# Four graph layers on one core: the last node stage's weights loaded one stage earlier and split at the start of the third edge stage

## The chip, the core and the metric

The kernel runs on one core of a Trainium2 chip. The metric is device time in microseconds (us) of one execution. Engines are called TensorE (PE), VectorE (DVE), ScalarE (ACT), GpSimd (POOL) and SyncE (SP). SyncE and ScalarE issue plain DMAs, GpSimd the indirect ones (gathers by a list of row numbers). All of them run on the same 16 DMA engines.

## What is computed

Four graph layers over 10,000 nodes of 512 features and 5,000 edges, in float32, each behind a layer norm and a relu and added to its input. The change touches the third layer:

```python
h = jnp.maximum(_layernorm(x, axis=-1), 0.0)
deg = segment_sum(ones, row); dis = rsqrt(deg)          # with self loops
norm = dis[row] * dis[col]
hW = h @ W.T + b
x = x + relu(segment_sum(norm[:, None] * hW[row], col))
```

The fourth layer uses `W_fc` (here `WfT`), `b_gcn` and `b_fc`. A constant vector made from these, `b_gcn @ W_fc.T + b_fc`, is added to all rows in the third layer's node stage already.

## The kernel before

The program is a row of stages, each a block in which every engine has its own instruction stream; between stages all engines meet at a barrier (L104). The three stages that matter here:

- **`layer1_nodes`** (the second node stage, 20 groups of 4 x 128 rows). SyncE loads groups of `x1` from group 4 on, each when VectorE's `summed` says that a buffer is free (the first four groups were loaded in the stage before), and stores `x2`. GpSimd gathers run sums of the edges into `n_G` (L1897, four gathers a group, from three buffers) and adds `beta` (L1906). TensorE adds two terms in PSUM (L2035, L2037), VectorE takes statistics (L1965), weighs (L1975) and sums (L1989), ScalarE normalises and takes roots. GpSimd's gather of group g from 3 on waits for TensorE's last product of group g - 3.
- **`layer2_edges`** (the third edge stage, 40 tiles of 128 edges). GpSimd gathers one tile of `x2` rows after another into `f_X` (L2099); the gather of tile t waits until that of tile t - 4 has landed. VectorE makes `heads` (a helper, L1587), and for each group of four tiles zeroes the first row's scales (`mask`, L2135), which waits for all four gathers of the group. ScalarE normalises (L2109) and rounds to `Yh` (L2124), VectorE takes the rest `Yl` (L2139, called the split of a tile), TensorE sums rows of equal target with `match` into `s` and with `heads` into `c`, VectorE evicts `s` to `f_T` (L2146), and SyncE stores `f_T` to `T2` (L2085) out of four buffers.
- **`layer2_nodes`** (the third node stage) needs the weight `W` as two halves `g_Wh` and `g_Wl`, the bias `g_bias` and the constant `g_const`.

What `layer2_nodes` needs is made in `layer2_edges`, between its tiles. ScalarE issues five loads as tile 4 begins (`load_weights`): `W2nT`, `WfT` and the vector `b_gcn`, `b_fc` spread over all partitions, and the third layer's bias spread likewise. The raw weights and vectors lie in `g_G`, a buffer that the node stage fills with gathers later. At tile 16 ScalarE copies the weight to `g_Wh` (`split_on_act`, L126), VectorE waits for the loads and spreads `b_gcn` over 128 columns (`bgw`, L2158), at tile 18 it takes the rest `g_Wl` (`split_on_dve`, L131) and TensorE multiplies `bgw` with `WfT` (L2182), and at tile 20 VectorE adds `b_fc`. ScalarE also loads the first four groups of `x2` for the node stage, at tiles 16, 20, 24 and 28 (L2119). After its last gather GpSimd clears `g_G` (L2103).

VectorE's order in the tiles of the edge stage is written out by hand:

```python
for t in range(ET):
    if t % GROUP == 0 and t + GROUP < ET:
        mask(t // GROUP + 1)
    ...
    if t + 2 < ET:
        split(t + 2)
    out(t)
```

so that before the first eviction `out(0)` it runs `mask(0)`, `split(0)`, `split(1)`, `mask(1)` and `split(2)`.

Of the kernel before, what the change touches and what calls it, by code (L numbers as in the profile page):

```python
# [57 lines left out]
def over(ap, shape):  # L58
    return ap.broadcast_to(shape)
# [1753 lines left out]

def layer1_nodes(nc, core, a, keep, x1, T1, x2, ahead):

# [9 lines left out]
    stored = [sem(f"n_st{b}") for b in range(RO)]  # L1825
    last_rows = sem("n_lastrows")

    with ExitStack() as st:
# [19 lines left out]
        with nc.Block() as block:  # L1848
            @block.sync
            def _(sp):  # L1850
# [19 lines left out]
                for b in range(RX):  # L1870
                    sp.sem_inc(x_loaded[b], 16)
                for g in range(NG - 1):
                    if g % 2 and g >= 3:
                        store(g - 3)
                        store(g - 2)
                    if g + RX < NG:
                        sp.wait_ge(summed, g + 1)
                        load(g + RX)
# [3 lines left out]
                for b in range(RO):  # L1882
                    sp.wait_ge(stored[b], 16 * (NG // RO - b // 2))
                sp.wait_ge(last_rows, 16 * (GROUP + 3))

            @block.gpsimd
# [153 lines left out]

def layer2_edges(nc, core, a, keep, x2, match, T2, ahead):

# [5 lines left out]
    stored = [sem(f"f_st{b}") for b in range(GROUP)]  # L2048
    w_loaded, w_hi, w_lo, wide, const_ready, const_out, next_loaded = (
        sem("f_" + n) for n in ("w", "whi", "wlo", "wide", "const", "constout", "next"))  # L2050
    RS = 2
    W = XW
    HW = W // 2
    with ExitStack() as st:
# [8 lines left out]
        k = core.ps(st, "f_k_ps", [P, 512])  # L2063
        spare = ahead["G"][:, :, :, :].rearrange("p b j f -> p (b j f)")
        Wraw = spare[:, 0:KF * F].rearrange("p (k n) -> p k n", n=F)
        Wf, bf = spare[:, KF * F:(KF + 1) * F], spare[:, (KF + 1) * F:(KF + 2) * F]
        bgw, bg = spare[:, (KF + 2) * F:(KF + 2) * F + P], spare[:, (KF + 2) * F + P:(KF + 2) * F + P + 1]
        RX = ahead["X"].shape[1]

        def load_weights(act):  # L2070
            act.dma_start(Wraw, a["W2nT"].rearrange("(k p) n -> p k n", p=P)).then_inc(w_loaded, 16)
            act.dma_start(Wf, a["WfT"]).then_inc(w_loaded, 16)
            act.dma_start(bg, a["L3_gnn_b_gcn"].rearrange("(p o) -> p o", o=1)).then_inc(w_loaded, 16)
            act.dma_start(bf, a["L3_gnn_b_fc"].rearrange("(o n) -> o n", o=1).broadcast_to([P, F])).then_inc(w_loaded, 16)
            act.dma_start(ahead["bias"][:, :], a["L2_gnn_b"].rearrange("(o n) -> o n", o=1).broadcast_to([P, F])).then_inc(w_loaded, 16)

# [3 lines left out]
        with nc.Block() as block:  # L2080
# [24 lines left out]
            @block.scalar  # L2105
            def _(act):
                def norm_row(t):
                    act.wait_ge(masked, t // GROUP + 1)
                    act.activation(X[:, t, 0:F], X[:, t, 0:F], ACT.Relu, bias=X[:, t, F + 3:XW],  # L2109
                                   scale=X[:, t, F + 2:F + 3]).then_inc(h_ready, 1)  # L2110

                norm_row(0)
                norm_row(1)
                for t in range(ET):
                    if t == GROUP:
                        load_weights(act)
                    elif t % GROUP == 0 and 0 < t // GROUP - 3 <= RX:
                        g = t // GROUP - 4
                        act.dma_start(ahead["X"][:, g, :, :], group_rows(x2, g, XW)).then_inc(next_loaded, 16)  # L2119
                    if t == 4 * GROUP:  # L2120
                        split_on_act(act, Wraw, ahead["Wh"][:, :, :], w_loaded, 16 * 5, w_hi)
                    act.wait_ge(h_ready, t + 1)
                    act.wait_ge(row_ready, t + 1)
                    act.copy(Yh[:, t % GROUP, :], X[:, t, :]).then_inc(y_hi, 1)  # L2124
                    if t + 2 < ET:
                        norm_row(t + 2)

            @block.vector
            def _(dve):
                def mask(g):  # L2130

                    for j in range(GROUP):
                        dve.wait_ge(x_loaded[j], 16 * (g + 1))
                    own = X[0:1, GROUP * g:GROUP * g + GROUP, F:XW]
                    dve.tensor_scalar(own, own, 0.0, None, ALU.mult).then_inc(masked, 1)  # L2135
# [12 lines left out]
                dve.memset(zeros[:, :], 0.0).then_inc(init, 1)  # L2148
                head_matrix(dve, keep, heads).then_inc(init, 1)
                mask(0)  # L2150
                split(0)
                split(1)
                for t in range(ET):
                    if t % GROUP == 0 and t + GROUP < ET:
                        mask(t // GROUP + 1)
                    if t == 4 * GROUP:
                        dve.wait_ge(w_loaded, 16 * 5)
                        dve.tensor_copy(bgw, over(bg, [P, P])).then_inc(wide, 1)  # L2158
                    elif t == 4 * GROUP + 2:
                        split_on_dve(dve, Wraw, ahead["Wh"][:, :, :], ahead["Wl"][:, :, :], w_hi, 1, w_lo)  # L2160
                    elif t == 5 * GROUP:
                        dve.wait_ge(const_ready, 1)
                        dve.tensor_tensor(ahead["const"][:, :], k[:, :], bf, ALU.add).then_inc(const_out, 1)
                    if t + 2 < ET:
                        split(t + 2)
                    out(t)
# [5 lines left out]
            def _(pe):  # L2172
# [3 lines left out]
                for h in range(2):  # L2176
                    pe.matmul(c[0:ET, h, 0:HW], zeros[:, 0:ET], zeros[:, :], start=True, stop=False)
                for t in range(ET):
                    j, b = t % GROUP, t % RS
                    if t == 4 * GROUP + 2:  # L2180
                        pe.wait_ge(wide, 1)
                        pe.matmul(k[:, :], bgw, Wf, start=True, stop=True).then_inc(const_ready, 1)  # L2182
                    pe.wait_ge(y_lo, t + 1)
# [628 lines left out]
def program(nc, a, out, stop_after=9):  # L2812
    core = Core(nc)
    with core.whole:
# [32 lines left out]
        with ExitStack() as m:  # L2847
# [13 lines left out]
            if stop_after >= 4:  # L2861
                core.run(layer1_nodes, a, keep, x1, T1, x2, ahead)
            after.close()
            if stop_after >= 5:
                right = lambda n, s, d=F32: core.sb(nodes, "g_" + n, s, d, side="right")
                coming = {"X": right("X", [P, 4, GROUP, XW]), "G": right("G", [P, 2, GROUP, F + 2]),
                          "Wh": right("Wh", [P, KF, F], F32R), "Wl": right("Wl", [P, KF, F], F32R),
                          "bias": right("bias", [P, F]), "const": right("const", [P, F])}
                core.run(layer2_edges, a, keep, x2, match, T2, coming)
            if stop_after >= 6:  # L2870
# [65 lines left out]
```

## Time and profile before

| what | us |
|---|---|
| median of three runs | 2680.8 |
| fastest and slowest of the three | 2678.44 and 2684.7 |
| the profiled execution's own time | 2684.97 |
| its span | 2683.2 |
| VectorE's first instruction of the third edge stage | 2115.27 |
| its last instruction there | 2209.35 |
| second node stage, GpSimd's first gather | 1896.93 |

The span is the time from the first to the last record of the profiled execution; all times in the rows below are counted from its start. A row of a timeline gives the start, the duration, the engine, the line, the operation with what it writes and reads and its shape, and in square brackets how long its engine stood idle before it and what ended that.

### The profile page before, as it was taken

Reading aid. Unit: us, or ns where it says so; the run is one execution under the profiler, and the core shown is the slowest. Engines: PE = TensorE matmul, PEld = TensorE weight load, DVE = VectorE, ACT = ScalarE, POOL = GpSimd, SP = SyncE. Lnnn points to the kernel's source line nnn. Section 1 sums busy time; section 2 is a strip of 40 time slices with the busy share of each in tenths; the row PEclk is TensorE's granted clock in tenths of the full one; section 3 lists DMA queues with packets and bytes.
Section 4 is the critical chain, followed back from the end, with each engine's and each line's share of the span. In section 5 each row is a group of like instructions: output and inputs, shape, how many; then the busy total and the mean of one; then the engine's idle time right before and its main releaser. Section 6 shows DMA issues by size and latency. Waiting matters only on the chain. (4 is left out here: it accounts for less than half of the span.)

```text
span 2683.2 us, 39090 instructions
## 1 busy us (share of the span) xinstructions
PE 2366.9 (88%) x13331; PEld 2026.0 (76%) x13331; DVE 1523.1 (57%) x3032; ACT 1065.8 (40%) x1929; POOL 779.1 (29%) x665
## 2 busy tenths in 40 slices
PE   7889999999999899999999959977777368999666
PEld 7878898998889789999999948866333256777555
DVE  6733333232323466666666644449799666778654
ACT  2234333343433433333333326643577353333342
POOL 1001010100100111111111134416688445665575
PEclk9989999999999899999999979989988688999888
DMA  6101010100101323333332233423377584776553
GB/s 220 49 9 60 20 59 20 41 22 15 59 20 59 111 86 127 124 114 120 109 108 103 68 118 103 117 105 118 124 280 262 176 294 156 261 263 235 187 173 124
DMA packets 119715, 323.27 MB, mean 120 GB/s; under 512 B 26268, under 2 KB 39708, under 8 KB 102346
## 3 DMA queue, kind: packets, MB, share of 16 engines
q1 hardware_dynamic: 74962, 221.10, 22.7%
q0 software_dynamic: 41696, 95.08, 11.7%
q10 hardware_dynamic: 2976, 6.07, 0.8%
q8 instruction: 43, 0.70, 0.1%
q14 instruction: 38, 0.31, 0.0%
HBM read 240.62 MB, written 128.49 MB: 138 GB/s over the span
## 5 line engine op out<-in xcount | busy, mean ns | idle before, releaser
L137 PE MATMUL b_y_ps<-W23h,b_Rh 128*128 128x320 f32 x800 | 249.2, 311 | 0.0
L138 PE MATMUL b_y_ps<-W23l,b_Rh 128*128 128x320 f32 x800 | 246.0, 308 | 0.0
L139 PE MATMUL b_y_ps<-W23h,b_Rl 128*128 128x320 f32 x800 | 246.0, 308 | 0.0
L1064 POOL DMA_INDIRECT c_G<-T,c_idx x80 | 83.5, 1044 | 451.4 <-DVE c_U L1168 429.0
L137 PE MATMUL b_hid_ps<-b_hTh,W1h 128*128 128x512 f32 x500 | 201.1, 402 | 7.9 <-ACT b_Rh L668 7.9
L137 PE MATMUL c_u_ps<-W1h,c_hTh 128*128 128x320 f32 x640 | 201.2, 314 | 1.4 <-DVE c_U L1168 1.4
L139 PE MATMUL b_hid_ps<-b_hTh,W1l 128*128 128x512 f32 x500 | 199.9, 400 | 0.0
L138 PE MATMUL b_hid_ps<-b_hTl,W1h 128*128 128x512 f32 x500 | 199.8, 400 | 0.0
L766 DVE TENSOR_TENSOR b_Rl<-b_R,b_Rh 128x512 fp32r<-128x512 f32 x100 | 69.2, 692 | 226.8 <-ACT b_Rh L668 226.8
L138 PE MATMUL c_u_ps<-W1l,c_hTh 128*128 128x320 f32 x640 | 197.7, 309 | 0.0
L139 PE MATMUL c_u_ps<-W1h,c_hTl 128*128 128x320 f32 x640 | 197.7, 309 | 0.0
L608 POOL DMA_INDIRECT b_X<-in_x,b_idx x32 | 32.2, 1008 | 490.8 <-PE b_tp_ps L869 482.3
L137 PE MATMUL c_o_ps<-W1h,c_zh 128*128 128x512 f32 x400 | 162.9, 407 | 0.0
L1101 ACT ACTIVATE c_R<-c_tp_ps,c_b 128x512 f32<-128x512 f32 x100 | 69.0, 690 | 231.5 <-PE c_tp_ps L1255 231.5
L138 PE MATMUL c_o_ps<-W1l,c_zh 128*128 128x512 f32 x400 | 158.0, 395 | 0.0
L139 PE MATMUL c_o_ps<-W1h,c_zl 128*128 128x512 f32 x400 | 157.8, 395 | 0.0
L791 DVE TENSOR_TENSOR b_Yl<-b_y_ps,b_Yh 128x320 fp32r<-128x320 f32 x80 | 39.3, 491 | 202.8 <-ACT b_Yh L680 202.8
L138 PEld LDWEIGHTS b_y_ps<-W23l,b_Rh 128*128 128x128 f32 x800 | 150.1, 188 | 0.5
L137 PEld LDWEIGHTS b_y_ps<-W23h,b_Rh 128*128 128x128 f32 x800 | 150.0, 188 | 0.4
L139 PEld LDWEIGHTS b_y_ps<-W23h,b_Rl 128*128 128x128 f32 x800 | 149.9, 187 | 0.0
L667 ACT ACTIVATE b_R<-b_hid_ps,b 128x512 f32<-128x512 f32 x100 | 68.9, 689 | 184.0 <-PE b_hid_ps L139 173.5
L680 ACT CAST b_Yh<-b_y_ps 128x320 fp32r<-128x320 f32 x80 | 34.1, 427 | 249.4 <-PE b_y_ps L139 249.4
(423 smaller groups left out, 6869.5 us busy)
## 6 DMA issues: line engine op xcount, KB each, us to landing
n_X<-x SPq DMA_DIRECT2D x20, 1028.0 KB, 7.2
x<-c_XB SPq DMA_DIRECT2D x19, 1028.0 KB, 3.9
b_X<-in_x SPq DMA_DIRECT2D x19, 1024.0 KB, 5.2
c_XB<-in_x SPq DMA_DIRECT2D x19, 1024.0 KB, 5.4
x<-g_O SPq DMA_DIRECT2D x19, 1024.0 KB, 3.8
out<-g_B SPq DMA_DIRECT2D x19, 1024.0 KB, 4.8
x<-n_O SPq DMA_DIRECT2D x18, 1032.0 KB, 10.0
g_X<-x SPq DMA_DIRECT2D x16, 1032.0 KB, 6.8
```

The costliest lines, as they stand in the source:

```text
L137: pe.matmul(out, ah, bh, start=first, stop=False)
L138: pe.matmul(out, ah, bl, start=False, stop=False)
L139: return pe.matmul(out, al, bh, start=False, stop=last)
L608: pool.indirect_dma_start(X[:, i // GROUP, i % GROUP, :], None, a["x"][:, :], bass.IndirectOffsetOnAxis(idx[:, i:i + 1], 0), bounds_check= ...
L667: act.activation(R[:, :], hid[:, m % 2, :], ACT.Relu, bias=l0["b1"][:, m:m + 1]).then_inc(relu_ready, 1)
L680: act.copy(Yh[:, t % 2, h * HALF:(h + 1) * HALF], y[:, h, 0:HALF]).then_inc(y_hi, 1)
L766: dve.tensor_tensor(Rl[:, m, :], R[:, :], Rh[:, m, :].bitcast(F32), ALU.subtract).then_inc(hid_lo, 1)
L791: dve.tensor_tensor(Yl[:, t % 2, w], y[:, h, 0:HALF], Yh[:, t % 2, w].bitcast(F32), ALU.subtract).then_inc(y_out[h], 1)
L1064: pool.indirect_dma_start(G[:, i // GROUP, i % GROUP, :], None, T0[:, :], bass.IndirectOffsetOnAxis(idx[:, i:i + 1], 0), bounds_check=ROWS ...
L1101: act.activation(R[:, k % 2, :], tp[:, k % 2, :], ACT.Relu, bias=b3[:, c:c + 1]).then_inc(z_hi, 1)
```

## The change

The five loads go to SyncE, ahead of its loop in `layer1_nodes`. Their tiles (`g_G` and `g_bias`) are allocated before that stage, on the left of the memory and not on its right. In `layer2_edges` ScalarE begins with the copy to `g_Wh`, VectorE runs the spreading and the split of the weight right behind `heads`, TensorE the product ahead of tile 0, and the sum with `b_fc` moves from tile 20 to tile 4. Tiles 0 and 1 get a mask of their own, and the group mask of group 0 covers tiles 2 and 3 alone.

```diff
@@ layer1_nodes
+    w_loaded = sem("n_w")
...
                 for b in range(RX):
                     sp.sem_inc(x_loaded[b], 16)
+                Wraw, Wf, bf, bgw, bg = vectors
+                sp.dma_start(Wraw, a["W2nT"].rearrange("(k p) n -> p k n", p=P)).then_inc(w_loaded, 16)
+                sp.dma_start(Wf, a["WfT"]).then_inc(w_loaded, 16)
+                sp.dma_start(bg, a["L3_gnn_b_gcn"].rearrange("(p o) -> p o", o=1)).then_inc(w_loaded, 16)
+                sp.dma_start(bf, a["L3_gnn_b_fc"].rearrange("(o n) -> o n", o=1).broadcast_to([P, F])).then_inc(w_loaded, 16)
+                sp.dma_start(bias[:, :], a["L2_gnn_b"].rearrange("(o n) -> o n", o=1).broadcast_to([P, F])).then_inc(w_loaded, 16)
                 for g in range(NG - 1):
...
                 sp.wait_ge(last_rows, 16 * (GROUP + 3))
+                sp.wait_ge(w_loaded, 16 * 5)
@@ layer2_edges, scalar
                 def norm_row(t):
-                    act.wait_ge(masked, t // GROUP + 1)
+                    act.wait_ge(masked, t + 1 if t < 2 else t // GROUP + 3)
...
+                act.copy(ahead["Wh"][:, :, :], Wraw).then_inc(w_hi, 1)
                 norm_row(0)
                 norm_row(1)
                 for t in range(ET):
-                    if t == GROUP:
-                        load_weights(act)
-                    elif t % GROUP == 0 and 0 < t // GROUP - 3 <= RX:
+                    if t % GROUP == 0 and 0 < t // GROUP - 3 <= RX:
...
-                    if t == 4 * GROUP:
-                        split_on_act(act, Wraw, ahead["Wh"][:, :, :], w_loaded, 16 * 5, w_hi)
@@ layer2_edges, vector
+                def mask_tile(t):
+                    dve.wait_ge(x_loaded[t], 16)
+                    dve.tensor_scalar(X[0:1, t, F:XW], X[0:1, t, F:XW], 0.0, None, ALU.mult).then_inc(masked, 1)
...
-                    own = X[0:1, GROUP * g:GROUP * g + GROUP, F:XW]
+                    own = X[0:1, GROUP * g + (0 if g else 2):GROUP * g + GROUP, F:XW]
...
                 head_matrix(dve, keep, heads).then_inc(init, 1)
+                dve.tensor_copy(bgw, over(bg, [P, P])).then_inc(wide, 1)
+                split_on_dve(dve, Wraw, ahead["Wh"][:, :, :], ahead["Wl"][:, :, :], w_hi, 1, w_lo)
+                mask_tile(0)
+                mask_tile(1)
+                split(0)
                 mask(0)
-                split(0)
                 split(1)
...
-                    if t == 4 * GROUP:
-                        dve.wait_ge(w_loaded, 16 * 5)
-                        dve.tensor_copy(bgw, over(bg, [P, P])).then_inc(wide, 1)
-                    elif t == 4 * GROUP + 2:
-                        split_on_dve(dve, Wraw, ahead["Wh"][:, :, :], ahead["Wl"][:, :, :], w_hi, 1, w_lo)
-                    elif t == 5 * GROUP:
+                    if t == GROUP:
                         dve.wait_ge(const_ready, 1)
                         dve.tensor_tensor(ahead["const"][:, :], k[:, :], bf, ALU.add).then_inc(const_out, 1)
@@ layer2_edges, tensor
+                pe.wait_ge(wide, 1)
+                pe.matmul(k[:, :], bgw, Wf, start=True, stop=True).then_inc(const_ready, 1)
                 for t in range(ET):
...
-                    if t == 4 * GROUP + 2:
-                        pe.wait_ge(wide, 1)
-                        pe.matmul(k[:, :], bgw, Wf, start=True, stop=True).then_inc(const_ready, 1)
@@ program
+                G, bias = core.sb(m, "g_G", [P, 2, GROUP, F + 2]), core.sb(m, "g_bias", [P, F])
```

## Rows read from the trace of the kernel before

**Rows 1.** Busy time by slice, DMA share and GB/s last; sum of twelve slices, 2135 to 2195.
```profile
2120.00:2125.00 5.00, 0.00 (x0) 0.00 (x0) 0.03 (x1) 0.00 (x0) 3.78 (x5) 0.50 0.74 189
...
2135.00:2140.00 5.00, 2.38 (x16) 1.86 (x16) 1.88 (x5) 1.51 (x3) 1.66 (x2) 1.00 1.00 369
...
2190.00:2195.00 5.00, 4.35 (x23) 3.62 (x23) 2.94 (x6) 2.58 (x5) 2.03 (x2) 0.63 1.02 384
...
sum 60.00, PE 39.93 PEld 31.60 DVE 38.21 ACT 35.98 POOL 29.76; mean PE 3.33 PEld 2.63 DVE 3.18 ACT 3.00 POOL 2.48
```

**Rows 2.** Waits of GpSimd, 2110 to 2215: total us, times, longest.
```profile
POOL f_X L2099 <- DMA f_X<-x,src: 24.0, 14, 3.9
```

**Rows 3.** DMA queues, 2131 to 2146 (15 us): packets, MB, share of 16 engines; q10 is ScalarE's.
```profile
DMA packets 2343, 4.93 MB, mean 328 GB/s; under 512 B 384, under 2 KB 384, under 8 KB 2342
...
q10 hardware_dynamic: 1104, 1.84, 41.0%
```

**Rows 4.** DMA queues and issues, 2146 to 2154 (8 us), with median landing time.
```profile
DMA packets 1116, 2.63 MB, mean 328 GB/s; under 512 B 162, under 2 KB 162, under 8 KB 1116
...
f_X<-x,src POOLq DMA_INDIRECT x5, 5.8
```

**Rows 5.** Start of the third edge stage, by engine timelines; first the gathers' summary (ns min/median/max).
```profile
L2099 POOL DMA_INDIRECT f_X<-x,src x40: 992/998/2219, 2115.9 to 2193.0; - x40
...
2115.46 1.76 DVE L1587 TENSOR_TENSOR f_heads<-heads,dstk 128x1600 fp32r<-128x1600 int32 x1
2115.89 2.22 POOL L2099 DMA_INDIRECT f_X<-x,src  x1 [28.57 <-POOLq L104]
2118.41 1.00 POOL L2099 DMA_INDIRECT f_X<-x,src  x1 [0.30 <-issue]
...
2124.97 0.16 DVE L2135 TENSOR_SCALAR f_X<-f_X 1x16 f32<-1x16 f32 x1 [7.75 <-DMA f_X<-x,src]
2126.22 0.99 POOL L2099 DMA_INDIRECT f_X<-x,src  x1 [0.30 <-DMA f_X<-x,src]
2127.23 0.70 DVE L2139 TENSOR_TENSOR f_Yl<-f_X,f_Yh 128x516 fp32r<-128x516 f32 x1 [2.10 <-ACT f_Yh L2124]
2127.52 1.28 POOL L2099 DMA_INDIRECT f_X<-x,src  x1 [0.30 <-DMA f_X<-x,src]
...
2130.05 0.16 DVE L2135 TENSOR_SCALAR f_X<-f_X 1x16 f32<-1x16 f32 x1 [0.89 <-DMA f_X<-x,src]
...
2133.43 0.62 ACT L2124 CAST f_Yh<-f_X 128x516 fp32r<-128x516 f32 x1 [1.14 <-PE f_c_ps L2195]
```

**Rows 6.** The moved work in its old place, and a gather beside it (timelines).
```profile
2156.48 1.88 ACT L126 CAST g_Wh<-g_G 128x2048 fp32r<-128x2048 f32 x1
...
2165.19 0.21 DVE L2158 COPY g_G<-g_G 128x128 f32<-128x128 f32 x1
...
2168.57 2.30 DVE L131 TENSOR_TENSOR g_Wl<-g_G,g_Wh 128x2048 fp32r<-128x2048 f32 x1
...
2170.15 1.60 POOL L2099 DMA_INDIRECT f_X<-x,src  x1 [0.60 <-issue]
```

**Rows 7.** Second node stage: timelines of VectorE and GpSimd; last, landings of `n_G` gathers.
```profile
1912.49 0.70 DVE L1965 BATCH_NORM_STATS2 nz_raw<-n_z_ps 128x6 f32<-128x512 f32 x1 [1.02 <-PE n_z_ps L2037]
...
1916.77 1.40 POOL L1897 DMA_INDIRECT n_G<-T,slot  x1 [0.30 <-issue]
...
1951.33 4.18 POOL L1906 TENSOR_TENSOR n_X<-n_X,n_beta 128x2048 f32<-128x2048 f32 x1
...
1961.03 4.17 POOL L1906 TENSOR_TENSOR n_X<-n_X,n_beta 128x2048 f32<-128x2048 f32 x1
...
1970.31 4.18 POOL L1906 TENSOR_TENSOR n_X<-n_X,n_beta 128x2048 f32<-128x2048 f32 x1
...
2079.28 8.60 DVE L1989 SCALAR_TENSOR_TENSOR n_O<-n_W,nz_rstd,n_X 128x512 f32<-128x512 f32 x1 [0.20 <-POOL n_X L1906]
...
DMA to landing us min/median/max: 2.6/5.5/10.2
```

More of the change, by code:

```diff
@@ L1810, in _, with layer1_nodes @@
                 mm.then_inc(row_ready, 1)
-def layer1_nodes(nc, core, a, keep, x1, T1, x2, ahead):
+def layer1_nodes(nc, core, a, keep, x1, T1, x2, ahead, vectors, bias):
     sem = core.sem
@@ L2037, in _, with layer2_edges @@
                         pe.matmul(z[:, i, :], keep["ident"][:, :], H[:, g % 2, j, :], start=False, stop=True).then_inc(z_ready, 1)
-def layer2_edges(nc, core, a, keep, x2, match, T2, ahead):
+def layer2_edges(nc, core, a, keep, x2, match, T2, ahead, vectors):
     sem = core.sem
@@ L2048, in layer2_edges @@
     stored = [sem(f"f_st{b}") for b in range(GROUP)]
-    w_loaded, w_hi, w_lo, wide, const_ready, const_out, next_loaded = (
-        sem("f_" + n) for n in ("w", "whi", "wlo", "wide", "const", "constout", "next"))
+    w_hi, w_lo, wide, const_ready, const_out, next_loaded = (
+        sem("f_" + n) for n in ("whi", "wlo", "wide", "const", "constout", "next"))
     RS = 2
@@ L2063, in layer2_edges @@
         k = core.ps(st, "f_k_ps", [P, 512])
[L2064 to L2067, printed above, removed]
+        Wraw, Wf, bf, bgw, bg = vectors
         RX = ahead["X"].shape[1]
[L2070 to L2075, printed above, removed]
         def halves(v):
@@ L2861, in program @@
             if stop_after >= 4:
-                core.run(layer1_nodes, a, keep, x1, T1, x2, ahead)
+                G, bias = core.sb(m, "g_G", [P, 2, GROUP, F + 2]), core.sb(m, "g_bias", [P, F])
+                spare = G[:, :, :, :].rearrange("p b j f -> p (b j f)")
+                weights, wide = KF * F, (KF + 2) * F
+                vectors = (spare[:, 0:weights].rearrange("p (k n) -> p k n", n=F), spare[:, weights:weights + F],
+                           spare[:, weights + F:wide], spare[:, wide:wide + P], spare[:, wide + P:wide + P + 1])
+                core.run(layer1_nodes, a, keep, x1, T1, x2, ahead, vectors, bias)
             after.close()
@@ L2865, in program @@
                 right = lambda n, s, d=F32: core.sb(nodes, "g_" + n, s, d, side="right")
-                coming = {"X": right("X", [P, 4, GROUP, XW]), "G": right("G", [P, 2, GROUP, F + 2]),
+                coming = {"X": right("X", [P, 4, GROUP, XW]), "G": G,
                           "Wh": right("Wh", [P, KF, F], F32R), "Wl": right("Wl", [P, KF, F], F32R),
-                          "bias": right("bias", [P, F]), "const": right("const", [P, F])}
-                core.run(layer2_edges, a, keep, x2, match, T2, coming)
+                          "bias": bias, "const": right("const", [P, F])}
+                core.run(layer2_edges, a, keep, x2, match, T2, coming, vectors)
             if stop_after >= 6:
```

## The prediction

> **What bounds the kernel now.** I read first the table by slices of 5 us, to find the third edge stage and see what is full there, then the DMA queues in two stretches of it, then the timelines of VectorE and GpSimd at its start, and last the waits and the same timelines in the second node stage, where the loads go. The third edge stage begins with VectorE's `heads` at 2115.46. For its first ten microseconds only gathers are in flight and the 16 DMA engines are 0.74 busy [rows 1]. From 2135 to 2195 their share is between 0.91 and 1.05 in all twelve slices, of which the first and the last are shown [rows 1], while VectorE is busy 3.18 us of 5 in their mean and GpSimd 2.48. GpSimd, which issues the 40 gathers with at most four in flight, lost 24.0 us to gathers that had not landed [rows 2]. So the stage moves as fast as the DMA engines empty. In 2131 to 2146 three queues share them: ScalarE's queue, which carries the weights and vectors alone in this stretch, has 41.0% of the engines' time for its 1.84 MB [rows 3]. Right after, with gathers and T stores alone, the engines still move 328 GB/s, and bring five gathers in 8 us, 1.6 us for a tile [rows 4]; GpSimd could issue one each 1.3 us [rows 5].
>
> **The loads leave the edge stage.** What they give back is the DMA time that they took. By the queue's own share it is 0.410 x 15 = 6.15 us. By the rate at which the others are served in their place it is 1.84 MB / 328 GB/s = 5.6 us [rows 3, 4]. At the fastest rate in a row of this stage, 384 GB/s [rows 1], it would be 4.8 us. I take 5.6, since [rows 4] is the same stage with the same two kinds of transfer and no weights, and keep 4.8 and 6.15 as ends. ScalarE also loses its five DMA issues; the cast of tile 4 stood 1.14 us behind the last of them [rows 5]. That I cost at nothing, because the DMA engines are full at that moment; without that cover it is worth 1.1 us at most.
>
> **The first two masks.** A tile's own mask lets ScalarE start at about 2121.5 instead of 2125 (the group's mask ran at 2124.97 [rows 5]). Worth 0: VectorE's order puts the first eviction of T behind the mask of tiles 4 to 7, which ran at 2130.05, as soon as the gather issued at 2126.22 had landed [rows 5]. GpSimd has no slack before that: from 2118.41 to 2126.22 it issues six gathers more, one each 1.3 us, with 0.30 between them. So the first store goes out no sooner. Two small TENSOR_SCALARs of 0.16 us more are covered by the wait of 7.75 us before the first mask.
>
> **The split moves to the start.** ScalarE's copy (1.88 us), the spreading of the bias (0.21), VectorE's split (2.30) and TensorE's one product, which is not on the path, now run between 2115 and 2120 [rows 5, 6]. ScalarE and VectorE have nothing to do before the first landing, after 2120, so their own time costs nothing; without that cover it would be 2.3 us. Queued behind the split on VectorE are the masks, and ScalarE and TensorE wait for those. But GpSimd is not indifferent. A gather that begins while VectorE runs a TENSOR_TENSOR with both inputs in SBUF finishes 0.87 to 0.89 us after that operation ends, whatever its start: the first gather, begun at 2115.89 under `heads` (ending 2117.22), ends at 2118.11; the one at 2127.52 under a split ending 2127.93 ends at 2128.80; the one at 2170.15 under the weight split ending 2170.87 ends at 2171.75 [rows 5, 6]. The median of the 40 is 0.998 [rows 5]. In the changed kernel `heads` ends at 2117.2, the spreading at 2117.4, the weight split at 2119.7. The second gather (2118.41) falls into it and ends at 2119.7 + 0.88 = 2120.6 instead of 2119.4: 1.2 us. As the gathers up to tile 7 are bound by GpSimd's issue, the whole stage is late by that. Ends: 0 if nothing is held, and 2120.6 - 2118.1 = 2.5 if the first gather too is kept out until the split ends. I take 1.2, because in the row at 2170.15 the gather got in although VectorE went on at once with another such operation.
>
> By a rule of the Trainium skill this cost should not be there: SBUF — State Buffer, section "Who interferes with whom", tells that `tensor_tensor` did not hold up DMAs in its probe, since it takes only the read side of the port pair that VectorE shares with GpSimd, and infers that writing descriptors needs the write side. By that the sum would be 1.2 us better. The three rows above speak against it for an indirect gather.
>
> **The loads enter the second node stage.** SyncE issues them as its first work there and has nothing queued behind them before the load of group 4, which waits for VectorE's first sum; the wait added at the stage's end is long met. The price lies in the first gathers of `n_G`, which now share the DMA engines with 1.84 MB: landings in that stage take 2.6 us at the least, 5.5 in the median, 10.2 at most [rows 7]. So the first group may be 0 to 7.6 us late, and by the median 2.9. I cost this at 0. GpSimd sets that stage's end: its adds follow each other with only gathers between them (9.70 and 9.28 us apart in the two steps shown), and the last of them hold VectorE's sum of 512 columns from 2079.28 for 8.60 us, where a split of 516 columns takes 0.70 [rows 5, 7]: nearly 8 us of slack for VectorE. GpSimd itself would feel the lateness only where its gather of group 3 (1916.77) waits for group 0's last product, which was there by 1912.49: 4.3 us of slack. Past that, up to 7.6 - 4.3 = 3.3 us would come through.
>
> **The sum.** -5.6 + 1.2 + 0 + 0 = -4.4 us. The profiled execution took 2684.97 us (span 2683.2 and 1.8 around it), 4.2 above the median of 2680.8 and at the upper end of the three runs. It becomes 2680.6, and the median 2676.4.
>
> **The rivals.**
> 1. Nothing is held: the 1.2 us are not there, because VectorE's split falls between two gathers or does not block them. For it: the median gather takes 0.998 us although VectorE is busy for most of the stage [rows 1, 5]. Against it: the split lasts longer than the 1.3 us between gathers, and the three rows. Time: 2680.8 - 5.6 to - 6.15, some 2675. The page of the Trainium skill named above, SBUF — State Buffer, speaks for this case.
> 2. The DMA time is not given back: the four-deep rings of gathers and T buffers, not the engines, set the pace, and gaps open where the weights were. For it: GpSimd's waits are waits for a landing, not for a free engine. Against it: 328 GB/s at a full share with no weights in flight [rows 4]. It then gains the 1.14 us of ScalarE's wait at most and pays 1.2: 2680.8.
> 3. Slower: the late start re-paces the second node stage. VectorE's sums also have both inputs in SBUF, and where they meet GpSimd's gathers, GpSimd's step is 9.70 us and not 9.28 [rows 7]; now the two kinds alternate. If VectorE's lateness made every one of the 16 steps with gathers a long one, 8 steps would grow by 0.42, 3.4 us; with the 3.3 us above that is 6.7, and with the gain of 4.4 a loss of 2.3: 2683.1. It decides from the point where the lateness of group 0 passes 4.3 us; the median landing puts it at 2.9, which is against it.
>
> **How the numbers follow.** Forecast 0.55, rival 1 0.13, rival 2 0.18, rival 3 0.08, and 0.06 for a shift of that same pacing to the good (up to 3.4 us more). The forecast's own range is -2.3 (4.8 - 2.5) to -6.15. The range 2672.5 to 2681.5 takes in rivals 1 and 2 and the three runs' scatter of 6 us, and leaves rival 3 out. 0.2%, or 5.4 us, is about what a measurement of this kernel can tell from no change. The forecast lies 1 us short of it, so a third of its chance and most of rival 1's count as faster: 0.32. Slower by that much needs the worst of rival 3: 0.05. Within: 0.63.
>
> **What would show it.** In the changed profile the DMA share from 2131 of the edge stage on should be as full as before, with the last gather issued 4 to 5 us sooner after the stage's first; the second gather should last about 2.2 us and end 0.88 after the weight split; the first T store should leave about 1 us later after `heads` than now; the node stage should have the same length from its first GpSimd add to its last. I am wrong if the DMA share falls to 0.8 where the weights were, if gather two takes 1.00 us, or if the node stage's adds move apart.

## The result and the profile after

The changed kernel takes 2690.86 us (median of four runs, 2688.55 to 2694.27), the kernel before 2680.72 (four runs, 2678.44 to 2684.7): ratio 1.0034, interval 1.0022 to 1.0047, so some 9 us slower. The forecast was 4.4 us faster, and the range ended at 2681.5. The prediction was wrong in sign and size.

The profiled execution took 2694.27 us (span 2692.6). Stage by stage, from VectorE's and ScalarE's first instructions of each:

| stretch | before, us | after, us |
|---|---|---|
| up to ScalarE's first work on `n_D` (second node stage begins) | 1896.11 | 1895.49 |
| from there to VectorE's last group of sums (`n_O`) | 209.45 | 219.80 |
| `heads` to the next stage's first VectorE instruction | 98.01 | 98.24 |

The edge stage, from which the loads were taken, has kept its length. The node stage, into which they went, has grown by 10.35.

**The node stage.** First the slice of 5 us in which the loads arrive, of before and of after (columns as in [rows 1]), then TensorE's first product on a gathered group in both.

```profile
1900.00:1905.00 5.00, 1.28 (x2) 0.77 (x3) 0.50 (x1) 4.98 (x10) 3.78 (x5) 0.50 0.29 81
```

After:

```profile
1900.00:1905.00 5.00, 0.00 (x0) 0.00 (x0) 0.00 (x0) 4.86 (x8) 3.80 (x4) 0.50 0.96 300
```

TensorE's timeline, before, then after:

```profile
1903.72 2.07 PE L2035 MATMUL n_z_ps<-n_G,n_D 128*128 128x512 f32 x2 [11.57 <-DMA n_G<-T,slot]
```

```profile
1906.02 2.08 PE L2043 MATMUL n_z_ps<-n_G,n_D 128*128 128x512 f32 x2 [14.50 <-DMA n_G<-T,slot]
```

The stage began 0.62 earlier and TensorE 2.30 later: group 0 is 2.9 us late, the value that the prediction had from the median landing. What follows from it is in the timelines of VectorE and GpSimd. Before:

```profile
1916.54 0.75 DVE L1989 SCALAR_TENSOR_TENSOR n_O<-n_W,nz_rstd,n_X 128x512 f32<-128x512 f32 x1
...
1918.56 0.75 DVE L1989 SCALAR_TENSOR_TENSOR n_O<-n_W,nz_rstd,n_X 128x512 f32<-128x512 f32 x1
...
1926.35 0.75 DVE L1989 SCALAR_TENSOR_TENSOR n_O<-n_W,nz_rstd,n_X 128x512 f32<-128x512 f32 x1 [1.06 <-POOL n_X L1906]
```

```profile
1922.14 4.17 POOL L1906 TENSOR_TENSOR n_X<-n_X,n_beta 128x2048 f32<-128x2048 f32 x1
...
2074.91 12.40 POOL L1906 TENSOR_TENSOR n_X<-n_X,n_beta 128x2048 f32<-128x2048 f32 x3
```

The four sums of group 0 end at 1918.56 + 0.75 = 1919.31, and GpSimd's add of group 1 begins at 1922.14: 2.8 us of room. VectorE is then ready for group 1 ahead of GpSimd and waits 1.06 for the add. Its sums meet an add only at the end, where three of them run without a gather between (12.40 us) and hold a sum for 8.60 [rows 7]. After:

```profile
1919.13 0.75 DVE L1997 SCALAR_TENSOR_TENSOR n_O<-n_W,nz_rstd,n_X 128x512 f32<-128x512 f32 x1
...
1921.15 5.03 DVE L1997 SCALAR_TENSOR_TENSOR n_O<-n_W,nz_rstd,n_X 128x512 f32<-128x512 f32 x1
...
1932.26 3.49 DVE L1997 SCALAR_TENSOR_TENSOR n_O<-n_W,nz_rstd,n_X 128x512 f32<-128x512 f32 x1
...
1945.21 0.75 DVE L1997 SCALAR_TENSOR_TENSOR n_O<-n_W,nz_rstd,n_X 128x512 f32<-128x512 f32 x1
...
1962.98 1.00 DVE L2016 TENSOR_TENSOR n_O<-n_inv,dis 128x8 f32<-128x8 f32 x1
...
2080.80 4.65 DVE L1997 SCALAR_TENSOR_TENSOR n_O<-n_W,nz_rstd,n_X 128x512 f32<-128x512 f32 x1
...
2095.00 4.64 DVE L1997 SCALAR_TENSOR_TENSOR n_O<-n_W,nz_rstd,n_X 128x512 f32<-128x512 f32 x1
```

```profile
1921.45 4.17 POOL L1914 TENSOR_TENSOR n_X<-n_X,n_beta 128x2048 f32<-128x2048 f32 x1
...
1931.00 4.19 POOL L1914 TENSOR_TENSOR n_X<-n_X,n_beta 128x2048 f32<-128x2048 f32 x1
...
1940.60 4.17 POOL L1914 TENSOR_TENSOR n_X<-n_X,n_beta 128x2048 f32<-128x2048 f32 x1
...
1959.77 4.18 POOL L1914 TENSOR_TENSOR n_X<-n_X,n_beta 128x2048 f32<-128x2048 f32 x1
...
2080.65 4.25 POOL L1914 TENSOR_TENSOR n_X<-n_X,n_beta 128x2048 f32<-128x2048 f32 x1 [1.07 <-ACT n_H L1936]
2094.87 4.22 POOL L1914 TENSOR_TENSOR n_X<-n_X,n_beta 128x2048 f32<-128x2048 f32 x1 [9.96 <-ACT n_H L1936]
```

The fourth sum of group 0 meets the add of group 1 and ends 0.56 after it (1926.18 against 1925.62): 5.03 us instead of 0.75. The first sum of group 1 then meets the add of group 2 (3.49). From group 2 on VectorE is one turn late (a turn is GpSimd's four gathers and one add, some 9.6 us): its sums start as the add of the *next* group ends (1945.21 after 1940.60 + 4.17), where before they started as the add of their own group ended. It does not make the turn good; every second group a small product of 128x8 also ends with an add (1962.98 + 1.00 against 1959.77 + 4.18). The kernel before has such products too, held by the add of their own group (1931.94 + 4.19), where one that meets no add takes 0.17:

```profile
1935.16 1.00 DVE L2008 TENSOR_TENSOR n_O<-n_inv,dis 128x8 f32<-128x8 f32 x1
```

Relative to the stage's start the sums of groups 0, 1, 2, 16 and 19 are 3.2, 6.5, 9.3, 10.8 and 10.4 us later than before: the first three differences are the late landing and the two holds. The last add waits 9.96 us, and two sums are held for 4.65 and 4.64 where one was held for 8.60. The loss is about one turn of GpSimd, not the time of the transfers.

**The edge stage.** Timelines of VectorE and GpSimd, after:

```profile
2125.29 1.76 DVE L1587 TENSOR_TENSOR f_heads<-heads,dstk 128x1600 fp32r<-128x1600 int32 x1
...
2127.09 2.29 DVE L131 TENSOR_TENSOR g_Wl<-g_G,g_Wh 128x2048 fp32r<-128x2048 f32 x1
...
2141.43 0.16 DVE L2134 TENSOR_SCALAR f_X<-f_X 1x16 f32<-1x16 f32 x1 [3.27 <-DMA f_X<-x,src]
...
2142.12 0.68 DVE L2145 COPY f_T<-f_s_ps 128x516 f32<-128x516 f32 x1
...
2150.16 0.16 DVE L2134 TENSOR_SCALAR f_X<-f_X 1x16 f32<-1x16 f32 x1 [3.41 <-DMA f_X<-x,src]
```

```profile
2128.24 2.02 POOL L2097 DMA_INDIRECT f_X<-x,src  x1 [0.30 <-issue]
...
2134.46 1.36 POOL L2097 DMA_INDIRECT f_X<-x,src  x1 [0.30 <-DMA f_X<-x,src]
...
2150.90 1.50 POOL L2097 DMA_INDIRECT f_X<-x,src  x1 [3.26 <-DMA f_X<-x,src]
```

The second gather is held as forecast: it ends at 2130.26, 0.88 after the weight split (2129.38). But VectorE and GpSimd both stand for 3.3 to 3.4 us before 2150.9. In the kernel before GpSimd has a stand of 3.35 too, ahead of 2139.12, while the DMA engines have a share of 1.02 (2135.46 to 2140.46); in the changed kernel the share falls right after the stand. The slice from 25 to 30 us after `heads`, before, then after (columns as in [rows 1]):

```profile
2140.46:2145.46 5.00, 3.72 (x19) 3.19 (x20) 3.87 (x7) 4.68 (x8) 3.26 (x3) 0.70 1.03 322
```

```profile
2150.29:2155.29 5.00, 3.02 (x14) 2.87 (x15) 4.92 (x10) 4.93 (x8) 3.50 (x3) 0.69 0.66 203
```

That 0.66 is one of the signs of being wrong that the prediction named. Another expectation of it fails here: the last gather starts 75.7 us after the stage's first, and before it was 77.1, so 1.4 us sooner and not 4 to 5.

The DMA queues in 30 us of the stage, from 15.54 us after `heads` (columns as in [rows 3]; q0 carries the gathers, q1 the T stores, q10 ScalarE's loads, with the next stage's first `X` among them), before, then after:

```profile
DMA packets 4087, 9.68 MB, mean 323 GB/s; under 512 B 626, under 2 KB 626, under 8 KB 3976
...
q0 software_dynamic: 1130, 3.74, 39.1%
q1 hardware_dynamic: 1740, 3.18, 30.2%
q10 hardware_dynamic: 1215, 2.74, 30.1%
```

```profile
DMA packets 3053, 8.07 MB, mean 269 GB/s; under 512 B 435, under 2 KB 435, under 8 KB 2940
...
q0 software_dynamic: 1196, 3.94, 47.7%
q1 hardware_dynamic: 1742, 3.19, 31.4%
q10 hardware_dynamic: 113, 0.92, 11.1%
```

With the weights gone, gathers and stores together moved 7.13 MB instead of 6.92. The queue of the loads gave up 1.8 MB and the others took 0.2 of it. The shares of the three queues add up to 99% of the engines' time before and to 90% after.

### The profile page after: what moved, and what is told of

It is laid out like the page before. It is cut to its first block and busy times, and to the rows that moved or that the text cites. A ratio compares the mean times of both kernels' runs of the same rounds, so it can differ in the third digit from the quotient of the medians.

```text
span 2692.6 us, 39093 instructions
## 1 busy us (share of the span) xinstructions
PE 2380.9 (88%) x13331; PEld 2035.9 (76%) x13331; DVE 1533.3 (57%) x3034; ACT 1065.4 (40%) x1929; POOL 780.1 (29%) x665
## 5 line engine op out<-in xcount | busy, mean ns | idle before, releaser
L791 DVE TENSOR_TENSOR b_Yl<-b_y_ps,b_Yh 128x320 fp32r<-128x320 f32 x80 | 39.2, 491 | 202.8 <-ACT b_Yh L680 202.8
L2043 PE MATMUL n_z_ps<-n_G,n_D 128*128 128x512 f32 x160 | 93.6, 670 | 51.5 <-ACT n_D L1929 36.5
```

The costliest lines, as they stand in the source:

```text
L791: dve.tensor_tensor(Yl[:, t % 2, w], y[:, h, 0:HALF], Yh[:, t % 2, w].bitcast(F32), ALU.subtract).then_inc(y_out[h], 1)
L2043: pe.matmul(z[:, i, :], D[:, g % 2, j, :], G[g % RG][:, j, :], start=True, stop=False)
```

## The experiments

Theory A: lateness of group 0 makes VectorE lose a turn against GpSimd's adds. Rival B: the DMA traffic of the early loads, or where they lie, makes the node stage long. Of the edge stage: its time is what the DMA engines can move (the forecast), or the order of work leaves them gaps (theory C). "Node" is ScalarE's first `n_D` to the last sums, "edge" is `heads` to the next stage, both from the profiled execution; ratios are against the kernel before on the same chip.

### Where the loads stand

`late_loads` issues them near the end of the node stage, and is otherwise the changed kernel; `loads_only` leaves them at its start, with split and masks where they were before; `late_old_edges` has both the late loads and the old order.

```diff
-                sp.dma_start(Wraw, a["W2nT"].rearrange("(k p) n -> p k n", p=P)).then_inc(w_loaded, 16)
...
                 for g in range(NG - 1):
...
+                    if g == NG - 3:
+                        sp.dma_start(Wraw, a["W2nT"].rearrange("(k p) n -> p k n", p=P)).then_inc(w_loaded, 16)
...
```

> The changed kernel with one edit: the five loads are issued at the end of SyncE's loop in the second node stage, not at its start. Theory A (the loads make the first gathered group of that stage some 3 us late, VectorE's sums then meet GpSimd's adds, each of which holds a sum for up to 4 us, and VectorE stays 10 us behind): that stage has the length of before, 209.4 us from ScalarE's first to VectorE's last group of sums and not 219.8, and the kernel stands within 2 us of the kernel before, about 2680. Theory B (the new place of the tiles in memory, or something else that the change does in that stage, makes it slow): it stays near 2690. Of the edge stage (98.0 us before from heads to the next stage's first VectorE instruction, 98.2 after) theory C, that the freed DMA time is lost in gaps, expects 97 to 99; the recorded forecast expected 93.6.

> The kernel before with the loads alone moved to the start of the second node stage: the split stays at tiles 16 and 18 and the masks stay by groups. Theory A: the node stage is 10 us longer, as in the changed kernel, though nothing of the edge stage's new order is there. Theory B with a cause in the edge stage's new order: node stage as before. Edge stage: if the DMA time of the weights is given back, 5.6 us less than 98.0, as no gather is held by a split at the start; if gaps take its place (theory C), 96 to 98.

> The loads issued at the end of SyncE's loop in the second node stage, and the edge stage in its old order (split at tiles 16 and 18, masks by groups) without them. Theory A: the node stage has the length of before (209 us from ScalarE's first to VectorE's last group of sums). Edge stage: the two kernels before that had the old edge stage with its loads took 100.0 us from heads to the next stage's first VectorE instruction on that chip, the one without them 96.1, the changed order 98.2. If moving the loads alone is worth some 4 us and the split at the start takes 2 of them back, this one takes 96 and the kernel is 4 us quicker than the kernel before. If the 96.1 was chance, it takes 98 to 100 and the time is that of before.

| kernel | us | ratio, interval | node | edge |
|---|---|---|---|---|
| late_loads | 2682.82 | 0.9996 (0.9987 to 1.0005) | 209.0 | 98.2 |
| loads_only | 2691.29 | 1.0028 (1.0016 to 1.0040) | 219.6 | 96.1 |
| late_old_edges | 2679.48 | 0.9986 (0.9977 to 0.9995) | 209.0 | 96.8 |

The loss comes with the early place of the loads alone: `loads_only` has it, `late_loads` has not. And the best that the plan gave, with no price in the node stage and none for the early split, is 0.9986, some 3.8 us. Its interval, 1.3 to 6.2 us, does not tell the 5.6 of the forecast from a smaller gain; the edge stage's own length does that better.

### Lateness without traffic

The kernel before, with VectorE held by clearing buffers that are not in use, once, ahead of the node stage's statistics: 1.76, 3.5, 4.4 and 6.2 us of it (`hold_1` to `hold_4`; the edit of the last is shown, `hold_1` has the first memset alone, `hold_2` the first two, `hold_3` half of the third as well).

```diff
+                dve.wait_ge(z_ready, 1)
+                dve.memset(W[:, :, :], 0.0)
+                dve.memset(O[:, RO - 1, :, 0:F], 0.0)
+                dve.memset(O[:, RO - 2, :, 0:F], 0.0)
+                dve.memset(O[:, 1, 0:2, 0:F], 0.0)
                 for g in range(NG):
                     stats2(g)
```

> The kernel before, with VectorE held once by a memset of 1.76 us ahead of its first statistics in the second node stage; no DMA is added. Theory A: a lateness of 1.8 us stays below the 2.5 to 3 us at which the fourth sum of group 0 meets GpSimd's add of group 1; it is taken up by VectorE's waits for GpSimd, and the node stage grows by 0 to 1 us. A rival by which lateness is passed on one to one expects 1.8 us; one by which it is the DMA traffic and not the lateness expects 0.

> The same with two memsets, 3.5 us in all. Theory A: the fourth sum of group 0 now meets GpSimd's add of group 1, VectorE is held for some 4 us there and some 3 more at the next, and the node stage grows by 8 to 11 us. The rival by which lateness is passed on one to one expects 3.5 us; the one by which it is the DMA traffic expects 0.

> The kernel before, with VectorE held by memsets of 4.4 us ahead of its first statistics of the second node stage. The earlier two holds, of 1.8 and 3.5 us, came out as only 0.1 and 1.0 us of lateness at the first sum, since VectorE waits there for a slow TensorE in any case; this one should make the sums some 2.0 us late. Theory A: below the point at which the fourth sum meets GpSimd's add of group 1 (some 2.9 us), so 0 to 1 us more. One to one: 2.0 more.

> The same with 6.2 us of memsets, which should make the first sums some 3.7 us late, with no DMA added. Theory A: the sums meet GpSimd's add, one is held for some 4 us in group 0 and one in group 1, and the node stage grows by 8 to 11 us. One to one: 3.7. Rival by which it is the DMA traffic: 0.

| kernel | group 0 late by | ratio, interval | node |
|---|---|---|---|
| hold_1 | 0.1 | 0.9998 (0.9988 to 1.0007) | 209.9 |
| hold_2 | 1.0 | 0.9995 (0.9985 to 1.0004) | 209.3 |
| hold_3 | 1.9 | 1.0038 (1.0025 to 1.0052) | 208.5 |
| hold_4 | 4.2 | 1.0037 (1.0023 to 1.0050) | 219.4 |

`hold_1` came out as expected (0.4 us more) and `hold_2` did not, but neither decides anything: of their doses only 0.1 and 1.0 us were left as lateness, as most was taken up by VectorE's own waits for TensorE ahead of the first sums, 1.02 each [rows 7]. `hold_4` gives the whole loss without a byte of the loads. Its VectorE, then its GpSimd:

```profile
1918.31 5.06 DVE L1989 SCALAR_TENSOR_TENSOR n_O<-n_W,nz_rstd,n_X 128x512 f32<-128x512 f32 x1
```

```profile
1918.63 4.18 POOL L1906 TENSOR_TENSOR n_X<-n_X,n_beta 128x2048 f32<-128x2048 f32 x1
```

Here it is the second sum that is held; the price is the same. `hold_3` stands near the point where it tips, and its expectation of 0 to 1 us missed: of its five runs one took 2681.08 us and four 2690.62 to 2692.99. The profiled one is that of 2681.08, whose sums were 1.9 us late; the fourth ended at 1919.79, 0.89 ahead of the add at 1920.68. How late the sums of the other four were is not known. More lateness past the point, 4.2 us in `hold_4`, costs no more than the 3.2 of the changed kernel.

### The order of adds and sums

`add_behind` is the changed kernel, in which one add, that of group 1, waits for VectorE's sums of group 0. `ordered_adds` is the kernel before with such a wait for every group from the second on (the edit shown), `after_ordered` the changed kernel with it.

```diff
                     pool.wait_ge(h_ready, GROUP * g + GROUP)
+                    if g:
+                        pool.wait_ge(row_summed, GROUP * g)
                     pool.sem_inc(go, 1)
```

> The changed kernel, its loads at the start as they are, with one wait more: GpSimd's add of group 1 waits until VectorE has made the four sums of group 0. The first gathers are as late as in the changed kernel. Theory A: no sum is held in group 0, GpSimd is less than 1 us late, and of the 10 us only 0 to 3 are left: node stage 209 to 213, kernel near the kernel before. A rival by which the late gathers themselves cost the time expects 219.8 still.

> The kernel before, nothing moved; GpSimd's add of each group from the second on waits until VectorE's four sums of the group before have ended, so that no add of GpSimd can run beside such a sum of the group that it could have taken the turn from. Theory A (VectorE's sums lose their turn to GpSimd's adds wherever the two meet, and the 8.60 us of the last hold in the kernel before lie on the path): the hold of 8.60 at the end of the second node stage is gone, the stage takes some 201.6 us instead of 209.45, and the kernel is about 8 us faster, ratio 0.997. Rival (the stage's end is set by GpSimd's own total of adds and gathers, the hold only fills a wait): stage 209 or longer, ratio 1.000 or above, since GpSimd now waits as well.

> The changed kernel with the same order of adds and sums: five loads still at the start of the second node stage, single masks and early split kept. Theory A: the 2.9 us of late landing then cost about 3 us at most and the stage takes 202 to 205 us; kernel 5 to 9 us faster than before, ratio 0.997 to 0.998. Rival B (the loads' DMA traffic itself, or the place of the weights in memory, makes the stage long): the stage stays near 219, ratio 1.003.

| kernel | us | ratio, interval | group 0 late by | node | edge |
|---|---|---|---|---|---|
| add_behind | 2680.78 | 0.9991 (0.9982 to 1.0001) | 3.0 | 209.2 | 96.5 |
| ordered_adds | 2674.97 | 0.9975 (0.9964 to 0.9985) | -0.2 | 201.5 | 99.0 |
| after_ordered | 2672.12 | 0.9955 (0.9939 to 0.9970) | 2.9 | 201.1 | 97.8 |

One wait in one place takes back the whole loss, with the early loads and the 3 us of lateness still there. GpSimd's timeline in `add_behind`:

```profile
1920.74 4.16 POOL L1916 TENSOR_TENSOR n_X<-n_X,n_beta 128x2048 f32<-128x2048 f32 x1 [0.70 <-DVE n_O L1999]
```

GpSimd waits 0.70 us once, and VectorE is back in its turn. Rival B is out: traffic and memory are those of the changed kernel. With all adds ordered the hold at the stage's end goes as well. `ordered_adds`, VectorE's first sum of group 17 and GpSimd's last two adds:

```profile
2075.57 0.75 DVE L1991 SCALAR_TENSOR_TENSOR n_O<-n_W,nz_rstd,n_X 128x512 f32<-128x512 f32 x1 [0.20 <-POOL n_X L1908]
```

```profile
2078.55 4.17 POOL L1908 TENSOR_TENSOR n_X<-n_X,n_beta 128x2048 f32<-128x2048 f32 x1 [3.16 <-DVE n_O L1991]
2088.03 4.16 POOL L1908 TENSOR_TENSOR n_X<-n_X,n_beta 128x2048 f32<-128x2048 f32 x1 [5.30 <-DVE n_O L1991]
```

GpSimd now waits 3.16 and 5.30 us, the sum takes 0.75 and not 8.60, and the stage is 8 us shorter: the hold in the kernel before lay on the path. (The whole kernel's ratio, 0.9975, is 6.7 us, with 8 inside its interval.)

### What the edge stage wants

`single_masks` is `late_old_edges` with an own mask for each tile, that of tile t+3 ahead of the split of t+2 (the first edit below); `all` is the same with ordered adds. `masks_ahead` and `all_ahead` put the mask one tile further ahead, t + GROUP for t + 3. `late_ordered` is `late_old_edges` with ordered adds. `more_loads` is the kernel before with two of the weights loaded twice in the edge stage (1.31 MB more; the second edit).

```diff
-                    if t % GROUP == 0 and t + GROUP < ET:
-                        mask(t // GROUP + 1)
+                    if t + 3 < ET:
+                        mask(t + 3)
```

```diff
+            act.dma_start(ahead["X"][:, 3, :, 0:F], a["W2nT"].rearrange("(k p) n -> p k n", p=P)).then_inc(w_loaded, 16)
+            act.dma_start(spare[:, (KF + 2) * F + 2 * P:(KF + 3) * F + 2 * P], a["WfT"]).then_inc(w_loaded, 16)
             act.dma_start(Wf, a["WfT"]).then_inc(w_loaded, 16)
```

> Loads issued late in the second node stage, the split where it was before, and in the third edge stage every tile is masked by an operation of its own as soon as its own gather has landed, where before four tiles wait for the last of their four gathers. Theory C (after the loads have left, gathers, masks by groups and T stores go in lockstep, and the wait for the fourth gather of a group leaves the DMA engines part empty): the stage gets up to 6 us shorter than the 96.8 us of the same kernel with masks by groups, 91 to 95, and the share in no slice of the middle falls below 0.9; ratio 0.996 to 0.998. Rival (the DMA engines are the bound at all times, the gap is made up later): 96 to 97, ratio 0.9986.

> Late loads, the split where it was before, single masks for all tiles, and the ordered adds. If the parts add up: about 8 us from the node stage, 1.3 to 2 from the loads that left the edge stage, 0 to 6 from the single masks; ratio 0.994 to 0.9965. If the node stage's gain is a rival's, 0.9975 at best.

> The kernel with single masks, but each tile's mask stands one tile further ahead in VectorE's order (tile t+4 ahead of the split of t+2, where it was t+3), so that ScalarE's row of tile t+2 no longer waits for a mask that stands behind the split of tile t. If that turn-taking of two engines was the whole loss of the kernel with single masks (edge stage 126.8 us), the stage comes back to 97 or less and the steps of 2.76 to 2.93 us per tile are gone. Theory C (the masks by groups waste the freed DMA time): 90 to 95 us, ratio 0.996 to 0.998. Rival (nothing is lost to the groups): 96 to 98, ratio 0.9986 to 0.9995.

> The same edge stage as in the kernel before this one, with late loads and with the ordered adds of the second node stage. If the gains add up: 8 us less than that kernel; ratio 0.989 to 0.994 by theory C, 0.9955 to 0.9965 by its rival.

> Late loads, the split and the masks where they were before, and the ordered adds; beside the changed kernel with ordered adds (0.9955) it tells whether early or late loads matter once the order of adds and sums is fixed. If lateness of 3 us at the first group is then absorbed: the same node stage of 201 to 202 us and the edge stage 96 to 97; ratio 0.995 to 0.9965. If early loads were better by themselves, ratio 0.997.

> The kernel before with 1.31 MB more loaded on ScalarE's queue beside the five loads of the third edge stage (the 1.05 MB and the 0.26 MB weights a second time, into buffers that are not in use there). By the forecast's rate of 328 GB/s the stage gets 4.0 us longer (some 102 to 103) and the kernel slower, ratio 1.0015. By the 2.2 us that 1.84 MB gave back in these runs, 1.6 us, ratio 1.0006.

| kernel | us | ratio, interval | node | edge |
|---|---|---|---|---|
| single_masks | 2710.52 | 1.0104 (1.0089 to 1.0120) | 209.0 | 126.8 |
| all | 2700.99 | 1.0065 (1.0051 to 1.0078) | 201.5 | 127.3 |
| masks_ahead | 2680.87 | 0.9990 (0.9981 to 1.0000) | 209.1 | 98.6 |
| all_ahead | 2671.82 | 0.9956 (0.9941 to 0.9971) | 201.3 | 96.1 |
| late_ordered | 2671.35 | 0.9951 (0.9936 to 0.9966) | 201.4 | 96.5 |
| more_loads | 2683.41 | 0.9999 (0.9990 to 1.0008) | 209.0 | 100.3 |

`single_masks` and `all` missed by 30 us, for a reason that neither theory had. ScalarE's timeline of `single_masks`, one row per tile shown:

```profile
2143.66 0.81 ACT L2108 ACTIVATE f_X<-f_X 128x512 f32<-128x512 f32 x1 [1.43 <-DVE f_X L2130]
...
2146.42 0.81 ACT L2108 ACTIVATE f_X<-f_X 128x512 f32<-128x512 f32 x1 [1.43 <-DVE f_X L2130]
```

ScalarE's row of tile t+2 needs the mask of t+2, which stands on VectorE behind the split of tile t, which needs ScalarE's cast of t: the two engines take turns, 2.76 us a tile. With the mask one tile further ahead the 30 us are gone. But the stage is then no shorter than with groups (98.6 and 96.1, where 90 to 95 was expected): theory C, as a cure by finer masks, has fallen.

`more_loads` shows the price of the bytes. The queues in the same 30 us, first of `more_loads`, then of `late_old_edges`, which has no weights there and on q10 only the next stage's first `X`:

```profile
DMA packets 4568, 10.02 MB, mean 334 GB/s; under 512 B 649, under 2 KB 649, under 8 KB 4565
...
q0 software_dynamic: 1171, 3.87, 39.2%
q10 hardware_dynamic: 1777, 3.15, 30.2%
q1 hardware_dynamic: 1618, 2.97, 29.0%
```

```profile
DMA packets 3175, 8.42 MB, mean 281 GB/s; under 512 B 447, under 2 KB 447, under 8 KB 3048
...
q0 software_dynamic: 1213, 4.01, 49.4%
q1 hardware_dynamic: 1824, 3.35, 30.4%
q10 hardware_dynamic: 136, 1.03, 9.8%
```

Gathers and stores moved 6.84 MB beside 3.15 on q10, 6.92 beside 2.74 in the kernel before, and 7.36 beside 1.03. So 1.71 MB more on q10, which is the weights in the main, displaced 0.44 MB of the others; at 281 GB/s that is 1.6 us. Nor were the engines kept as busy without the weights: the three shares add up to 99% in the kernel before, 98% in `more_loads` and 90% in `late_old_edges`. The stage lengths say much the same as the bytes. With the loads in it and the old order six profiled executions (before, the four holds, `ordered_adds`) have 97.2 to 100.1, mean 98.7; without them three (`loads_only`, `late_old_edges`, `late_ordered`) have 96.1 to 96.8, mean 96.5: 2.3 us. With the early split and no loads four (after, `late_loads`, `add_behind`, `after_ordered`) have 96.5 to 98.2, mean 97.7: the early split and masks cost 1.2 of it, though these two sets overlap. `more_loads` lies 1.6 above the mean of those six, though only 0.2 above the longest of them, and its ratio is 0.9999: its rival's 1.0006 is inside the interval, as is no change at all, and the forecast's 1.0015 is outside.

The three best, `late_ordered`, `after_ordered` and `all_ahead`, beat both kernels, with 0.9951, 0.9955 and 0.9956; they are not told apart. Once adds and sums are ordered, no difference between early and late loads is seen.

## Why the prediction was wrong

- **The step that failed** is "The loads enter the second node stage", costed at 0. The lateness came out as said (2.9 from the median landing, 2.9 measured), but that the two agree to a tenth is luck: the 2.9 is the stage's own median less its minimum, and in the stretch from 1895 to 1912 the median landing went from 2.9 to 3.9 and the longest from 3.6 to 6.2. The slack was wrong. It was sought in what GpSimd waits for (4.3 us until its gather of group 3), and VectorE was given "nearly 8 us of slack" because of the 8.60 hold at the end. But the limit was VectorE's room ahead of the add of group 1, 2.8 us, in two rows that the prediction does not use (1918.56 and 1922.14); passing it costs about a turn, 10.35 us, and not the excess. And the 8.60 was no slack: `ordered_adds` took it out and the stage ended 8 us sooner. I had read the hold as a sign that VectorE was early, where it was itself on the path.
- **The slower rival** came nearest: it named the place and lateness, but took GpSimd's gathers for what would meet the sums, put the point at 4.3 us, and the price at 6.7. The runs put the point between 1.9 (the profiled run of `hold_3`) and 3.0 (`loads_only`), which fits the 2.8, and its price at some 10.
- **The rule that decides** was on a page that the prediction used for the gathers alone. The 5.03 and 5.06 us sums show VectorE standing until an add of GpSimd ends. The Trainium skill, SBUF — State Buffer, section "Who interferes with whom", states that an instruction of VectorE with two inputs in SBUF contends with one of GpSimd that reads SBUF; its section "SBUF: two separate sides" states that whichever of the two starts first has the shared ports for its whole length while the other blocks. By that rule a sum that loses to one add is late by up to the add's 4.2 us, and the trace agrees: 5.03 and 5.06 us, where a sum alone takes 0.75. On who loses, the records do not fit as they stand: those two sums begin 0.30 and 0.32 ahead of the add and are the ones held.
- **The loads leave the edge stage** was mis-sized: -5.6 forecast, about -2 measured (2.3 from the stage lengths, 1.6 from the bytes displaced). [Rows 4] showed 328 GB/s at a full share, and I took that as the engines' limit. But the last slice of [rows 1], with nearly the same two kinds of transfer alone, has 384 GB/s at the same share, so 328 was no limit; in the runs 2.12 MB more on q10 took 0.52 MB from the others. Rival 2, that the time is not given back, was right for more than half of it. Its reason, gaps where the weights were, is seen: the three queues' shares fall from 99% to 90%, an estimate of 2.8 us of 30 in which engines stand idle, and the share to 0.66 in one slice. That the four-deep rings make the gaps was not isolated, and single masks did not cure them.
- **The split moves to the start** was right in its mechanism: the second gather took 2.02 us (2.2 forecast) and ended 0.88 after the split. The 1.2 us for the stage agrees with 97.7 against 96.5, within their scatter. The first T store came later, as forecast: the first eviction stands 16.8 us after `heads` (2142.12 - 2125.29), 15.3 before, so 1.5 us for the 1 forecast.
- **The first two masks**, worth 0, were right: that eviction waits behind the mask of tiles 4 to 7 at 2141.43.
- The sum with measured terms: -2.3 + 1.2 + 10.35 = +9.3; measured are 9.1 by the ratio (0.0034 x 2680.7) and 9.4 by the two spans. The pair by itself has +0.2 for the edge stage, not the -1.1 of these means; single executions scatter by more than that.

Left open: what else paces the edge stage, as neither fewer bytes nor finer masks take much more than 2 us off it; and how late the sums were in the four runs of `hold_3` above 2690 us, of which none was profiled.

## What to carry to other kernels

Before a load is moved into an "idle" stretch, find the first instruction that it makes late, and read on *every* engine how far that is from the next long instruction which it must not meet; room of 2.8 us in one place was worth 10 us. A long hold on an engine is a cost to remove, not slack to spend: one semaphore that lets the short instructions go ahead of the long one made the stage 8 us shorter here. A DMA share near 1 tells that the engines have work, not that a further queue would have to take its bytes from the others: from the kernel before to `more_loads`, both at 98 to 99%, q10 carried 0.41 MB more in 30 us and the others 0.08 less.

## What was not expected of the hardware

- A sum of VectorE with two inputs in SBUF, whose record begins 0.30 to 0.32 us *ahead* of GpSimd's add, is still held until 0.56 after the add's end (1921.15 and 1921.45 in the changed kernel, 1918.31 and 1918.63 in `hold_4`). Adds that follow each other without a gather between hold it throughout (8.60 us).
- The loss has two values, with nothing seen between: `hold_3` with one dose took 2681.08 us in one run and 2690.62 to 2692.99 in four.
- The share of the DMA engines' time that a queue takes is not a price of its bytes: over 30 us the gathers took 49.4% for 4.01 MB in `late_old_edges` and 39.2% for 3.87 MB in `more_loads`, where 3.15 MB on q10 ran beside them. The 16 engines moved 281 GB/s in the first and 334 in the second.
